# Layer 1 in 2048-wide steps, with five pieces of a row block turned by PE and three by DMA

## The diff under test

Marks, products and maskings work on pairs of pieces (2048 columns) instead of single pieces. Pieces 0, 2, 4, 6 and 7 of a block are turned by PE, and 1, 3 and 5 by DMA; before, the even ones went by PE and the odd ones by DMA. `turned` is one PSUM buffer instead of two, and `absent` is twice as wide. The shared ring of four turned pieces becomes three places for PE's and two for DMA's. Loads, sums, products, the row-wise split, DMA turns and DVE's low part from PSUM are each placed one step earlier. ACT issues the row-wise high part ahead of the one from PSUM, and POOL its low part ahead of its product.

```diff
     UNROLL = 6
-    LOAD_AHEAD, SUM_AHEAD, SCALE_AHEAD, MASK_AHEAD = 20, 17, 16, 15
-    EXP_AHEAD, HIGH_AHEAD, LOW_AHEAD, DMA_AHEAD, PE_AHEAD, PSUM_LOW_AHEAD = 6, 5, 4, 3, 3, 2
-    HIGHS = 3
+    LOAD_AHEAD, SUM_AHEAD, SCALE_AHEAD, MASK_AHEAD = 21, 18, 17, 15
+    EXP_AHEAD, HIGH_AHEAD, LOW_AHEAD, DMA_AHEAD, PE_AHEAD, PSUM_LOW_AHEAD = 6, 6, 5, 4, 3, 3
+    BY_PE, BY_DMA = [0, 2, 4, 6, 7], [1, 3, 5]
+    PE_PLACES, DMA_PLACES = 3, 2
     PAIRS = STEPS // 2
...
         logits = sb("logits", [P, SLOTS, N], F32)
-        high = sb("high", [P, HIGHS, GROUP], F16)
-        wT_hi = sb("wT_hi", [P, RING, GROUP], F16)
-        wT_lo = sb("wT_lo", [P, RING, GROUP], F16)
+        high = sb("high", [P, len(BY_DMA), GROUP], F16)
+        dma_hi = sb("dma_hi", [P, DMA_PLACES, GROUP], F16)
+        dma_lo = sb("dma_lo", [P, DMA_PLACES, GROUP], F16)
+        pe_hi = sb("pe_hi", [P, PE_PLACES, GROUP], F16)
+        pe_lo = sb("pe_lo", [P, PE_PLACES, GROUP], F16)
         y = sb("y", [P, SLOTS, ROW], F32)
...
         pair_exp_sum = sb("pair_exp_sum", [P, SLOTS, PAIRS], F32)
...
-        turned = [ctx.enter_context(nc.psum_tensor(f"turned{i}", [P, GROUP], F32)) for i in range(2)]
+        turned = ctx.enter_context(nc.psum_tensor("turned", [P, GROUP], F32))
         acc = [ctx.enter_context(nc.psum_tensor(f"acc{i}", [P, 2 * D], F32)) for i in range(2)]
-        absent = ctx.enter_context(nc.psum_tensor("absent", [P, GROUP], F32))
+        absent = ctx.enter_context(nc.psum_tensor("absent", [P, 2 * GROUP], F32))
         scores_turned, top_turned, spread = acc[1], absent[:, 0:P], absent[:, P:P + 2]
...
+        def dma_piece(r, off, k):
+            return len(BY_DMA) * number(r, off) + BY_DMA.index(k)
+        def pe_piece(r, off, k):
+            return len(BY_PE) * number(r, off) + BY_PE.index(k)
+        def dma_place(off, k):
+            return dma_piece(0, off, k) % DMA_PLACES
+        def pe_place(off, k):
+            return pe_piece(0, off, k) % PE_PLACES
+        def await_place(eng, r, off, k, kinds, places):
+            i = kinds.index(k) - places
+            back, i = divmod(i, len(kinds))
+            if not static_below(r, number(r, off) + back, 0):
+                eng.wait_ge(multiplied, STEPS * number(r, off + back) + kinds[i] + 1)
+                return True
+            return False
         def await_dma_turned(eng, r, off, k):
...
-            eng.wait_ge(dma_turned[k % RING], 32 * (2 * number(r, off) + k // RING + 1))
+            rounds = UNROLL * len(BY_DMA) // DMA_PLACES * r + dma_piece(0, off, k) // DMA_PLACES
+            eng.wait_ge(dma_turned[dma_place(off, k)], 32 * (rounds + 1))
...
         def high_place(off, k):
...
-            return high[:, (PAIRS * off + k // 2) % HIGHS, :]
+            return high[:, BY_DMA.index(k), :]
...
             def turn(r, off, k):
-                sp.wait_ge(low_ready, PAIRS * number(r, off) + k // 2 + 1)
+                sp.wait_ge(low_ready, dma_piece(r, off, k) + 1)
                 sp.sem_inc(carried, 1)
-                g = STEPS * number(r, off) + k
-                if not static_below(r, g, RING):
-                    sp.wait_ge(multiplied, g - RING + 1)
+                if await_place(sp, r, off, k, BY_DMA, DMA_PLACES):
                     sp.sem_inc(carried, 1)
-                for to, of in ((wT_hi, high_place(off, k)), (wT_lo, low_place(off, k))):
-                    sp.dma_start_transpose(to[:, k % RING, :].rearrange("p (t i) -> p t i", i=P), of
-                                           ).then_inc(dma_turned[k % RING], 16)
+                u = dma_place(off, k)
+                for to, of in ((dma_hi, high_place(off, k)), (dma_lo, low_place(off, k))):
+                    sp.dma_start_transpose(to[:, u, :].rearrange("p (t i) -> p t i", i=P), of
+                                           ).then_inc(dma_turned[u], 16)
...
                     o, there, kk = ahead(off, t, k, DMA_AHEAD)
-                    if there and kk % 2 == 1:
+                    if there and kk in BY_DMA:
                         turn(r, o, kk)
...
-                        sp.wait_ge(masked, STEPS * number(r, o - 1) + kk + 2)
+                        sp.wait_ge(masked, PAIRS * number(r, o - 1) + kk // 2 + 1)
                         sp.sem_inc(carried, 1)
...
-            def scale(r, off, t, k):
-                o, there, _ = ahead(off, t, k, SCALE_AHEAD)
-                if not there:
-                    return
-                if t == -2 and k % 2 == 0:
+            def scale(r, off, t, o, k):
+                if t is not None and o == 0:
                     pool.wait_ge(scores_in[k // 2], 16)
-                if t is not None and t < 0:
+                if t is not None and o < 2:
                     pool.wait_ge(x_low, 2 * o + k // PAIRS + 1)
-                elif k % 2 == 0:
-                    pool.wait_ge(pe_turned, PAIRS * number(r, off) + k // 2 + 1)
                 else:
-                    await_dma_turned(pool, r, off, k)
+                    last = max(i for i in BY_PE if i <= k + 1)
+                    pool.wait_ge(pe_turned, pe_piece(r, o - 2, last) + 1)
+                    if k + 1 in BY_DMA:
+                        await_dma_turned(pool, r, o - 2, k + 1)
                 pool.wait_ge(adj_summed, PAIRS * number(r, o) + k // 2 + 1)
-                pool.tensor_tensor(chunk(o + 1, k), chunk(o, k), scores[:, k * GROUP:(k + 1) * GROUP],
-                                   ALU.mult).then_inc(scaled, 1)
+                pool.tensor_tensor(chunk(o + 1, k, 2), chunk(o, k, 2),
+                                   scores[:, k * GROUP:(k + 2) * GROUP], ALU.mult).then_inc(scaled, 1)
...
             def period(r, off, t):
                 for k in range(STEPS):
-                    scale(r, off, t, k)
                     o, there, kk = ahead(off, t, k, LOW_AHEAD)
-                    if there and kk % 2 == 1:
-                        pool.wait_ge(high_ready, PAIRS * number(r, o) + kk // 2 + 1)
+                    if there and kk in BY_DMA:
+                        pool.wait_ge(high_ready, dma_piece(r, o, kk) + 1)
                         pool.tensor_tensor(low_place(o, kk), chunk(o, kk), high_place(o, kk),
                                            ALU.subtract).then_inc(low_ready, 1)
+                    o, there, kk = ahead(off, t, k, SCALE_AHEAD)
+                    if there and kk % 2 == 0:
+                        scale(r, off, t, o, kk)
...
             def high_row(r, off, k):
-                if not static_below(r, PAIRS * number(r, off) + k // 2, HIGHS):
-                    await_dma_turned(act, r, off + (k - 2 * HIGHS) // STEPS, (k - 2 * HIGHS) % STEPS)
+                if not static_below(r, number(r, off), 1):
+                    await_dma_turned(act, r, off - 1, k)
                 act.wait_ge(exp_done, PAIRS * number(r, off) + k // 2 + 1)
...
             def high_from_psum(r, off, k):
-                g = STEPS * number(r, off) + k
-                act.wait_ge(pe_turned, PAIRS * number(r, off) + k // 2 + 1)
-                if not static_below(r, g, RING):
-                    act.wait_ge(multiplied, g - RING + 1)
-                act.activation(wT_hi[:, k % RING, :], turned[k // 2 % 2][:, :],
-                               ACT.Copy).then_inc(hi_ready, 1)
+                act.wait_ge(pe_turned, pe_piece(r, off, k) + 1)
+                await_place(act, r, off, k, BY_PE, PE_PLACES)
+                act.activation(pe_hi[:, pe_place(off, k), :], turned[:, :], ACT.Copy).then_inc(hi_ready, 1)
...
             def period(r, off, t):
...
                         x_high_part(X_PARTS.index((t, k)))
+                    o, there, kk = ahead(off, t, k, HIGH_AHEAD)
+                    if there and kk in BY_DMA:
+                        high_row(r, o, kk)
                     o, there, kk = ahead(off, t, k, PE_AHEAD)
-                    if there and kk % 2 == 0:
+                    if there and kk in BY_PE:
                         high_from_psum(r, o, kk)
-                    o, there, kk = ahead(off, t, k, HIGH_AHEAD)
-                    if there and kk % 2 == 1:
-                        high_row(r, o, kk)
                     o, there, kk = ahead(off, t, k, SUM_AHEAD)
...
             def mark(r, off, k):
-                g = STEPS * number(r, off) + k
-                if k % 2 == 0:
-                    dve.wait_ge(adj_summed, PAIRS * number(r, off) + k // 2 + 1)
-                if not static_below(r, g, 1):
-                    dve.wait_ge(masked, g)
-                dve.tensor_scalar(absent[:, :], chunk(off, k), 0.0, MASKED, ALU.is_equal, ALU.mult
+                m = PAIRS * number(r, off) + k // 2
+                dve.wait_ge(adj_summed, m + 1)
+                if not static_below(r, m, 1):
+                    dve.wait_ge(masked, m)
+                dve.tensor_scalar(absent[:, :], chunk(off, k, 2), 0.0, MASKED, ALU.is_equal, ALU.mult
                                   ).then_inc(marked, 1)
...
             def mask(r, off, k):
```

(84 more changed lines are left out.)

## The computation

```python
# attention
scores = inputs @ H_v                      # (N,)
mask = adj != 0.0                          # adj: 8192 x 8192, float32, 0.4% nonzero
logits = where(mask, adj * scores[None, :], -max)
e = where(mask, exp(logits - max(logits, axis=1)), 0)
x = layernorm(x + (e / sum(e, axis=1)) @ inputs)
# convolution (not touched by the change)
A_hat = adj + I;  d = sum(A_hat, axis=1) ** -0.5
x = layernorm(x + relu((d[:, None] * A_hat * d[None, :]) @ (x @ W.T)))
```

## Where the time went without the edit

| | |
|---|---|
| median of three runs | 3352.33 us |
| profiled execution, own time | 3353.98 us |
| its span | 3352.2 us |
| mean granted TensorE clock | 0.986 of full speed |
| PE, DVE, ACT, POOL busy over the span | 91%, 73%, 64%, 54% |
| DMA queue q1, share of 16 engines' span | 75.2% |
| POOL busy from 1900 us on (second half of the kernel) | 60.07 us of 1452 |

### Its profile

How to read it: one execution, slowest core, us unless ns; L and a number is a source line. 1 busy time by engine, 2 the same in 40 slices (tenths; PEclk the granted TensorE clock), 3 DMA queues, 4 the chain that set the end, 5 groups by cost and what they waited for, 6 DMA issues and landing times. The chain is left out here.

```text
span 3352.2 us, 51323 instructions
## 1 busy us (share of the span) xinstructions
PE 3063.2 (91%) x16644; PEld 2234.7 (67%) x16644; DVE 2453.7 (73%) x4415; ACT 2128.7 (64%) x2225; POOL 1804.2 (54%) x1078
## 2 busy tenths in 40 slices
PE   0798989899989898989899799999999999999998
PEld 0565555555555555555555588888888888888887
DVE  7999999899989998989998574455555445454444
ACT  5888888888888888888888454334344444444343
POOL 4999999999999999999998000000000000000000
PEclk9999999999999999999999899999999999999999
DMA  6899999999999999999998665555555555555553
GB/s 240 210 246 232 244 233 242 230 245 232 236 232 242 231 244 223 245 230 244 236 247 196 221 244 194 197 210 195 198 201 199 195 196 200 195 194 190 200 201 120
DMA packets 667782, 730.07 MB, mean 218 GB/s; under 512 B 551856, under 2 KB 601456, under 8 KB 601456
## 3 DMA queue, kind: packets, MB, share of 16 engines
q1 hardware_dynamic: 667504, 726.54, 75.2%
HBM read 575.28 MB, written 16.94 MB: 177 GB/s over the span
## 5 line engine op out<-in xcount | busy, mean ns | idle before, releaser
L570 PE MATMUL acc<-x_parts,wT_hi 128*128 128x512 f16 x4096 | 1378.2, 386 | 168.9 <-DMA wT_lo<-logits 148.8
L304 POOL TENSOR_TENSOR logits<-logits,scores 128x1024 f32<-128x1024 f32 x512 | 1215.5, 2399 | 95.8 <-ACT logits L339 72.8
L856 DVE TENSOR_TENSOR edges_lo<-edges,edges_hi 128x1024 fp32r<-128x1024 f32 x512 | 627.9, 1226 | 689.8 <-ACT edges_hi L779 688.8
L573 PE MATMUL acc<-x_parts,wT_lo 128*128 128x256 f16 x4096 | 1131.1, 276 | 0.6 <-issue 0.6
L779 ACT ACTIVATE edges_hi<-edges 128x1024 fp32r<-128x1024 f32 x512 | 543.0, 1061 | 853.9 <-PE a_acc L962 825.2
L570 PEld LDWEIGHTS acc<-x_parts,wT_hi 128*128 128x128 f16 x4096 | 405.7, 99 | 668.3 <-DMA wT_lo<-logits 174.8
L956 PE MATMUL a_acc<-edges_hi,support 128*128 128x512 f32 x2048 | 800.9, 391 | 20.4 <-DVE support L848 20.4
L959 PE MATMUL a_acc<-edges_lo,support 128*128 128x512 f32 x2048 | 797.7, 390 | 0.0
L962 PE MATMUL a_acc<-edges_hi,support 128*128 128x512 f32 x2048 | 797.6, 389 | 0.0
L748 POOL MEMSET passed<- 128x1 f16 x240 | 24.9, 104 | 1288.9 <-DMA edges<-in_adj_turned 1288.9
L439 DVE TENSOR_SCALAR absent<-logits 128x1024 f32<-128x1024 f32 x512 | 626.7, 1224 | 49.2 <-issue 31.4
(11 more groups left out here) (77 smaller groups left out, 1354.9 us busy)
## 6 DMA issues: line engine op xcount, KB each, us to landing
logits<-in_adj SPq DMA_DIRECT2D x256, 1024.0 KB, 5.3
edges<-in_adj_turned SPq DMA_DIRECT2D x256, 1024.0 KB, 4.6
y_rows<-y SPq DMA_DIRECT2D x64, 130.0 KB, 5.0
y_in<-y_rows SPq DMA_DIRECT2D x16, 520.0 KB, 3.9
x_again<-y_rows SPq DMA_DIRECT2D x16, 520.0 KB, 5.5
logits<-in_x SPq DMA_DIRECT2D x4, 2048.0 KB, 17.4
y<-in_x SPq DMA_DIRECT2D x64, 128.0 KB, 5.0
out<-y SPq DMA_DIRECT2D x16, 512.0 KB, 3.0
```

Source lines behind the costliest of these rows:

```text
L304: pool.tensor_tensor(chunk(o + 1, k), chunk(o, k), scores[:, k * GROUP:(k + 1) * GROUP], ALU.mult).then_inc(scaled, 1)
L570: pe.matmul(acc[off % 2][:, :], wT_hi[:, k % RING, tile], x_parts[:, j, :, :].rearrange("p a d -> p (a d)"), start=(j == 0), stop=(j == NB ...
L573: mm = pe.matmul(acc[off % 2][:, D:2 * D], wT_lo[:, k % RING, tile], x_parts[:, j, 0, :], start=False, stop=(j == NB - 1), skip_group_chec ...
L856: dve.tensor_tensor(low[:, k % RING, :], edges[:, k // 2 % PLACES, k % 2 * GROUP:(k % 2 + 1) * GROUP], high[:, k % RING, :].bitcast(F32), ...
```

## Forecast, written ahead of the run

The prediction took POOL to bound the first layer's 64 blocks at 27.9 us, the limit then passing to PE at 26.2 us plus 0.7 of waits, 26.9. About 64 us saved gave 3288 us, range 3250 to 3342.

## On the chip

The kernel now needs 1.9% more time.

| | before | after |
|---|---|---|
| median | 3351.43 us (3348.04 to 3353.3) | 3414.59 us (3411.15 to 3417.84) |
| ratio, 95% interval | | 1.0189, 1.0172 to 1.0207 |
| span of the profiled execution | 3352.2 us | 3414.8 us |
| mean granted TensorE clock | 0.986 | 0.984 |
| DMA queue q1, share of 16 engines' span | 75.2% | 67.0% |

The forecast was 3288 us, in a range of 3250 to 3342. The median before is here that of four runs: the three above and one more.

The account below looks back on a forecast made before the run.

Parts of the forecast that it names:

- POOL was the limit and would fall to about 24.9 us a block: First layer's row blocks: POOL, busy 27.05 us a block, bounds them; dropping one of four subtractions saves 2.15 us.
- PE would work 26.2 us and DVE 25.6: Work per first-layer block: PE rises from 25.2 with a fifth 1.04 us turn; DVE stays near 25.7.
- DVE's wider instructions pay for a fifth low part: DVE, per block: eight fewer instruction starts and four fewer small resets and readouts cancel an added 1.215 us.
- the idle time of the other engines was mostly the wait for what POOL feeds: First layer before: DVE, PE and ACT idle mostly waiting for POOL's output, including PE's 115.7 us for turned pieces.
- the block would go from 27.9 to 26.9 us, with 0.7 us of waits on PE: First-layer block: PE's 26.2 us becomes the limit, plus 0.7 us of waits; 1.0 us less than before.
- The strongest way to slower: Single PSUM buffer, pieces 6, 7 and 0: hand-overs stall PE, 28.6 us a block, 3395 us; slower given 0.16.
- a sum of 3.3 us against a step of 3.4: Shared PSUM buffer: turn 1.04, high part 1.00 and low part 1.215 us follow without gap within one step.
- Three stalls of 0.8 us: Hand-overs of the one PSUM buffer: with ACT and DVE busy on 2 us instructions, each could stall PE 0.8 us.
- fewer DMA turns would shorten PE's wait for them: First layer: a quarter of the DMA turns goes, shortening PE's wait for DMA-turned pieces; no separate size given.

## Afterwards

### Why the prediction was wrong

The main cause of the measured +63 us that the runs can name is the second PSUM buffer for pieces turned by PE, given up just when PE got a fifth piece in a step next to the fourth. With five pieces by PE and 1024-wide marks, one buffer took 3463.35 us and two took 3404.2: 59 us, and an undisturbed block (the length that most often recurs) of 28.6 us instead of 26.8. With four pieces by PE, two steps apart, one buffer in the kernel before cost only 13 us (3367.48 against 3354.12).

It is not the whole account. With one buffer, the 2048-wide marks and maskings gave back 38 to 49 us: the changed kernel took 3414.59 us where the same with 1024-wide ones took 3463.35. And with two buffers and narrow marks the kernel still took 45 us more than the kernel before; where these come from is not settled. The buffer's 59 us are also less than half of the 127 us between forecast and result. Two buffers with wide marks were not run, so what the buffer costs at that width is not shown.

- That POOL was the limit and would fall to about 24.9 us a block: its work fell from 27.05 to 24.3 us, and it then waited 185.1 us of 1200. That it was the limit fits the kernel before, whose undisturbed block took 27.0 us.
- That PE would work 26.2 us and DVE 25.6: right, 26.3 and 25.8. That DVE's wider instructions pay for a fifth low part held as well.
- That the idle time of the other engines was mostly the wait for what POOL feeds: too quick a reading. In the stretch from 400 to 1600 us of the kernel before, nearly all of ACT's idle time was the wait for loads, and no run shows how much of that stood behind POOL. Waits of the kernel before (us in total, how many, the longest):

```profile
ACT logits L339 <- DMA logits<-in_adj: 190.4, 103, 6.4
```

- That the block would go from 27.9 to 26.9 us, with 0.7 us of waits on PE, the new limit: this step failed. PE waited 90.0 us in 41.75 blocks for low parts alone, 2.2 us a block, and the block became 28.7 us. The forecast took the busiest engine plus a small allowance. It should have added up the ring that the single buffer closes: turn, high part, low part, and what stands between them in each engine's queue. In the block read in the trace, the low part of piece 6 ends 4.8 us after its turn ended, where the high part and the low part alone take 2.2 (1.00 and 1.22), because a row copy stands ahead on ACT and a 2.29 us mark on DVE. Queuing the DMA turns one step later left the time (3413.08 us) and the undisturbed block of 27.7 us as they were, so it is not the DMA queue that sets that block.
- The strongest way to slower named the one buffer and the hand-overs of pieces 6, 7 and 0, with 28.6 us a block and 3395 us; the outcome was 28.7 us and 3414.59. The place was right and the chance, 0.16, too low: a sum of 3.3 us against a step of 3.4 leaves no room for queues in order. That the block agrees so well is in part luck. Three stalls of 0.8 us were named; measured were 52 waits in 41.75 blocks, 1.7 us each on average. The undisturbed block took 27.7 us, and the rest of the mean comes from longer blocks that the sum did not have.
- That fewer DMA turns would shorten PE's wait for them: right, 105.8 us of 1200 became nothing. But PE's pauses only moved.
- That the DMA-turned pieces have two places, instead of a share in a ring of four, had no term in the forecast. That DMA turns waiting for a place hold SyncE's queue doesn't set the changed kernel's time (3413.08 us with them queued one step later), yet the two places seem to cost time elsewhere: with the turns again four by PE and four by DMA, and the DMA turns queued one step later, the kernel took 3439.67 us, and PE waited 122.9 us of 1200 for DMA-turned pieces.

Why the kernel with two buffers still takes 45 us more than the kernel before is not settled. Its undisturbed block is 26.8 us, less than the 27.0 before, but its mean is 28.3. DVE works 26.6 us of it, so late loads and the long blocks at the ends of the loop may not be made up; that is argued, not shown.

The Trainium skill, "PSUM — Partial Sum Buffer", section "Specifications (TRN2)", gives a partition 8 banks of 2 KiB. The kernels' tensors come to just that both times: two turned buffers of 4 KiB, `absent` of 4 and two accumulators of 2 before, one of 4, `absent` of 8 and the same accumulators after. So the wider mark was bought with the buffer; no run here had both.

### What to carry to other kernels

Where a change trades a second buffer for a wider instruction, add up the whole way round the buffer, with what each engine's queue puts in between, and hold that against the distance of its closest uses, not against their mean distance. Freed time on the busiest engine is a gain only if no ring through other engines is as long as the new block. A transfer that waits for a buffer also holds all that stands behind it in its queue: look at what the next loads are needed for before it is queued earlier.

### What the runs showed of the hardware

After PE's pause of 2.27 us that ended at 1042.53, in the kernel after, products ran at half speed for some 3 us. Timeline of PE:

```profile
1043.46 0.62 PE L596 MATMUL acc<-x_parts,pe_hi 128*128 128x512 f16 x1
...
1044.09 0.63 PE L596 MATMUL acc<-x_parts,pe_hi 128*128 128x512 f16 x1
...
1047.09 0.38 PE L596 MATMUL acc<-x_parts,pe_hi 128*128 128x512 f16 x1
...
1047.41 0.38 PE L596 MATMUL acc<-x_parts,pe_hi 128*128 128x512 f16 x1
```

The pairs of products start 0.63 us apart at first and 0.32 us at the end; the granted clock was 0.66 in 1042.5 to 1045.5, a mean of the 1.2 and the 2.4 GHz level, and 1.00 in 1048 to 1060. One block of the kernel before had a pause of 1.58 us and a granted clock of 1.00 after it. The length of the pause alone doesn't decide it: in the kernel after, a pause of 2.94 us ended at 925.86, and the granted clock was 1.00 in 925.86 to 929. The Trainium skill, "TensorE: Matmul & The Clock Gate", section "What's actually happening", has a gate set by how busy PE has lately been; the drop behind the pause of 2.27 us agrees in direction. Over the stretch from 400 to 1600 us the difference is small: 0.97 against 0.98 before.
